# Scan and output stages of a two-layer image block: two sets of loads issued from ScalarE's queue, one addition given to VectorE, the last product cut into column halves

## The diff under test

In the scan, the loads of rates and of first visits are issued by ScalarE between its own work: ten transfers of rates ahead of its first copy for each of groups 0 and 1, ten before the first decays, ten before the first unit, and ten after every eighth unit; six of first visits in each batch of the second half. GpSimd no longer adds the skip term to `toff`; VectorE adds it to the result in a second operation, and the skip term has two buffers. In the output stage the projection onto the last 64 channels becomes two products of 112 tokens, on the two halves of TensorE's columns; the 128 channels come after them, without the product with the identity, and VectorE adds their residual when it empties them; ScalarE copies 128 x 112 instead of 128 x 224 and 64 x 224. Each block has three stores instead of two.

```diff
-        ds, skip = S.sb("ds", [128, NDIR, DI]), S.sb("skip", [128, DI])
+        ds, skip = S.sb("ds", [128, NDIR, DI]), S.sb2("skip", [128, DI])
...
         def additions(n):
 
             P, c = unit(n)
-            return c + 1 if P == 0 else 0
+            return c + 1 - SECOND if P == 0 and c >= SECOND else 0
+
+        def adds_after(n):
+
+            P, c = unit(n)
+            return n >= 0 and (P == 0) == (c < SECOND)
+
+        def visits(n):
+
+            return len([k for k in range(n + 1) if adds_after(k)])
...
-            def load_rates(g):
-
-                after(sp, rates_ready, g - 1)
...
-            def load_first(P, batch):
-
-                s, c, twin = batch % 2, 2 * batch, NBATCH - 1 - batch
...
             for batch in range(1, NBUF - 1):
                 for P in range(PAIRS):
                     load(P, batch)
             ahead.load_constants(sp, a)
             for batch in range(NBATCH):
-                if batch % 2 == 0 and batch // 2 + 2 < NG:
-                    load_rates(batch // 2 + 2)
                 for P in range(PAIRS):
                     if batch + NBUF - 1 < NBATCH:
                         load(P, batch + NBUF - 1)
                 if 0 <= batch - AHEAD_AT < NB:
                     ahead.load_block(sp, batch - AHEAD_AT, z_dram)
-                if MIDDLE + 1 < batch + 1 < NBATCH and batch > MIDDLE:
-                    for P in range(PAIRS):
-                        load_first(P, batch + 1)
                 if batch == MIDDLE:
                     sp.wait_ge(first_blank, PAIRS * 2)
...
 
                 P, c = unit(n)
                 wait_loaded(pool, n)
-                after(pool, added[P], additions(n) - 1)
-                pool.tensor_tensor(skip[:], buffer(u, n)[:, 0:DI], ds[:, 0], ALU.mult).then_inc(skipped, 1)
-
-            def add_skip(n):
-
-                P, c = unit(n)
-                done(pool, toff_ready, n)
-                pool.wait_ge(skipped, c + 1)
-                pool.tensor_tensor(toff[P][:], toff[P][:], skip[:], ALU.add).then_inc(added[P], 1)
+                if c >= 2:
+                    done(pool, y_ready, n - 2 * PAIRS)
+                pool.tensor_tensor(skip[c % 2][:], buffer(u, n)[:, 0:DI], ds[:, 0], ALU.mult).then_inc(skipped, 1)
 
             def add_first(n):
...
                     to_end(n + 1)
                 if P == 0 and c >= SECOND:
                     add_first(n)
-                elif P == 0:
-                    add_skip(n)
                 if P == 1 and c + 1 < SECOND:
...
                 done(pe, xdt_ready, n)
                 done(pe, m_ready, n)
-                if (n - 1) % PAIRS and (n - 1) // PAIRS >= SECOND:
-                    pe.wait_ge(visited, (n - 1) // PAIRS + 1 - SECOND)
+                if adds_after(n - 1):
+                    pe.wait_ge(visited, visits(n - 1))
                 else:
                     done(pe, y_ready, n - 1)
...
+            def load_rates(g):
+
+                after(act, rates_ready, g - 1)
+                for P in range(PAIRS):
+                    image = u_dram[0].rearrange("(w h) c -> w h c", h=SIDE)[:, :, XW:UW]
+                    c = g * CHUNKS
+                    forwards = image[:, c:c + CHUNKS] if P == 0 else image[c:c + CHUNKS].rearrange("w h c -> h w c")
+                    act.dma_start(raw[g % 2][there, P], forwards).then_inc(rates_in[g % 2], 16)
+                    for j in range(CHUNKS):
+                        act.dma_start(raw[g % 2][back, P, j], chunk(u_dram[1], P, c + j, 1)[:, XW:UW]).then_inc(rates_in[g % 2], 16)
+
+            def load_first(P, batch):
+
+                s, c, twin = batch % 2, 2 * batch, NBATCH - 1 - batch
+                act.wait_ge(stored[P][twin % 2], (stores_ahead(twin) + 1) * 3 * 16)
+                act.wait_ge(first_blank, PAIRS * 2)
+                if batch > MIDDLE + 2:
+                    done(act, y_ready, (c - 3) * PAIRS + P)
+                act.dma_start(first[P][s][there], two_chunks(first_drams[P], P, c)).then_inc(first_in[P][s], 16)
+                for j in range(2):
+                    act.dma_start(first[P][s][back, j], chunk(first_drams[P], P, c + j, 1)).then_inc(first_in[P][s], 16)
+
...
                 act.activation(e[g % 2][:, :, :, at.start:at.stop].rearrange("p x h q -> p (x h) q"),
                                diff_ps[:, t % 2, 0:len(at) * GH].rearrange("p (q x) -> p x q", q=len(at)), ACT.Exp).then_inc(e_ready, 1)
 
+            act.wait_ge(raw_blank, 4)
+            load_rates(0)
+            load_rates(1)
             take_rates(0)
+            load_rates(2)
             decays(0)
             for t in range(SLICES):
                 decays_between(t)
             take_turned(0)
             take_turned(1)
             take_rates(1)
+            load_rates(3)
             for t in range(SLICES, LEAD):
                 decays_between(t)
             for n in range(UNITS):
...
                     decays(g + 1)
                 if n % GROUP == GROUP - 2 and g + 2 < NG:
                     take_rates(g + 2)
+                if n % GROUP == GROUP - 1 and g + 4 < NG:
+                    load_rates(g + 4)
+                batch = n // (2 * PAIRS)
+                if n % (2 * PAIRS) == 1 and MIDDLE < batch < NBATCH - 1:
+                    for P in range(PAIRS):
+                        load_first(P, batch + 1)
 
         @block.vector
...
 
                 wait_stored(dve, P, c // 2)
                 mine = y[P][s][:, c % 2]
-                if P == 0 or c < SECOND:
+                if adds_after(n):
+                    dve.tensor_tensor(mine, yd_ps[:, 0:DI], toff[P][:], ALU.add).then_inc(visited, 1)
+                    if P == 0:
+                        dve.wait_ge(skipped, c + 1)
+                        more = skip[c % 2][:]
+                    else:
+                        wait_first(dve, P, c // 2)
+                        more = first[P][c // 2 % 2][:, c % 2]
+                    dve.wait_ge(visited, visits(n))
+                    dve.tensor_tensor(mine, mine, more, ALU.add).then_inc(y_ready[P], 1)
+                else:
                     dve.tensor_tensor(mine, yd_ps[:, 0:DI], toff[P][:], ALU.add).then_inc(y_ready[P], 1)
-                else:
-                    dve.tensor_tensor(mine, yd_ps[:, 0:DI], toff[P][:], ALU.add).then_inc(visited, 1)
-                    wait_first(dve, P, c // 2)
-                    dve.wait_ge(visited, c + 1 - SECOND)
-                    dve.tensor_tensor(mine, mine, first[P][c // 2 % 2][:, c % 2], ALU.add).then_inc(y_ready[P], 1)
 
...
 
         t_bank = [[S.ps(f"t{s}{i}", [128, 2, LEN]) for i in range(2)] for s in range(2)]
         t_ps = [[t_bank[s][k // 2][:, k % 2] for k in range(IK)] for s in range(2)]
-        o_ps = [[S.ps(f"o{s}{k}", [c.stop - c.start, LEN]) for k, c in enumerate(CHANNELS_OF)] for s in range(2)]
+        o_ps, rest_ps = (S.ps(f"o{s}", [128, LEN]) for s in range(2)), (S.ps(f"rest{s}", [128, TOK]) for s in range(2))
...
-        sum_all, stats_ready, mv_ready, std_ready, inverted, rstd_ready, nrm_ready, turned, aff_ready, g_ready, projected, o_ready = (
-            S.sem(n) for n in ("sum_all", "stats_ready", "mv_ready", "std_ready", "inverted", "rstd_ready", "nrm_ready", "turned", "aff_ready", "g_ready", "projected", "o_ready"))
+        sum_all, stats_ready, mv_ready, std_ready, inverted, rstd_ready, nrm_ready, turned, aff_ready, g_ready, projected, rest_projected, o_ready, rest_ready = (
...
             STORE_BEHIND = NBUF + 2
 
             def store(n):
-                sp.wait_ge(o_ready, (n + 1) * KC)
-                for oc in range(KC):
-                    tokens = slice(n * LEN, (n + 1) * LEN)
-                    sp.dma_start(out[CHANNELS_OF[oc], tokens], x[rows(oc), oc, tokens]).then_inc(stored, 16)
+                sp.wait_ge(o_ready, n + 1)
+                sp.dma_start(out[0:CA, n * LEN:(n + 1) * LEN], x[:, 0, n * LEN:(n + 1) * LEN]).then_inc(stored, 16)
+                sp.wait_ge(rest_ready, n + 1)
+                for g in range(NG):
+                    sp.dma_start(out[CA:C, n * LEN + g * TOK:n * LEN + (g + 1) * TOK], rest[side(g), n]).then_inc(stored, 16)
 
...
                 after(dve, nrm_ready, n)
                 dve.scalar_tensor_tensor(out=shift[:], in0=mv[:, :, 0], scalar=-1.0, in1=rstd[n % 2][:], op0=ALU.mult, op1=ALU.mult).then_inc(rstd_ready, 1)
 
+            def residual(n):
+                mine = x[:, 0, n * LEN:(n + 1) * LEN]
...
                     gate(n - 1)
+                if n > 1:
+                    residual(n - 2)
             gate(N - 1)
+            for n in range(N - 2, N):
+                residual(n)
 
         @block.tensor
...
 
             def project(n):
                 s = n % 2
-                for oc in range(KC):
-
-                    after(pe, o_ready, (n - 2) * KC + oc + 1)
-
-                    pe.matmul(o_ps[s][oc][:], ident[rows(oc), rows(oc)], x[rows(oc), oc, n * LEN:(n + 1) * LEN], start=True, stop=False)
```

(54 more changed lines are left out.)

## What the kernel has to compute

```python
d_inner, K, R, N = 384, 4, 12, 64
xs = jnp.stack([x0, x1, x0[:, ::-1], x1[:, ::-1]], axis=2)
x_dbl = jnp.einsum('blkd,kcd->blkc', xs, x_proj_w)
dt = jax.nn.softplus(dts + dt_bias.reshape(K * R))
ys = _ssd_chunk_scan(xs_h, dt, A, Bs, Cs, R) + xs_h * Dmat      # Dmat: the skip
y = ys[:, :, 0] + ys[:, ::-1, 2] + unT(ys[:, :, 1]) + unT(ys[:, ::-1, 3])
y = (y - mu) / jnp.sqrt(var + 1e-05) * out_norm_g + out_norm_b
y = y * z
x = x + jnp.einsum('bhwd,cd->bhwc', y, out_proj_w)              # 384 -> 192 channels
# inside the scan, for each chunk:
Acum = jnp.cumsum(dt * A, axis=-1); Lmat = exp(Acum_q - Acum_s) where s <= q
Y_diag = einsum('bcqhn,bcshn,bchqs,bcshp->bcqhp', Cc, Bc, Lmat, xc * dt)
Y_off = einsum('bcqhn,bchpn,bchq->bcqhp', Cc, state_before, exp(Acum))
```

## The kernel as it stood

| | |
|---|---|
| time before, 3 runs | median 1139.46 us (1136.17 to 1152.0) |
| the profiled execution | 1135.09 us; span of its slowest core 1133.3 us |
| spans of the eight cores | 1114.3 to 1133.3 us |
| mean granted TensorE clock | 0.922 to 0.931 |
| busy over the span | PE 83%, DVE 52%, POOL 46%, ACT 46% |
| first use of the scan's rates by ScalarE | at 608.45 us, after 6.0 us of idle that a load ended |
| 640 to 760 us: VectorE's result waited for GpSimd's `toff` | 26.2 us, 17 times |
| 860 to 1000 us: VectorE's result waited for GpSimd's `toff` | 28.7 us, 9 times |
| 860 to 1000 us: GpSimd's `toff` waited for the load of `first` | 26.6 us, 7 times |
| 1000 to 1033 us, the last loads long issued | TensorE clock 1.00, DMA share 0.48 |
| output stage, 1060 to 1100 us and 1100 to 1133 us | DMA share 0.91 and 0.23, clock 0.80 and 1.00 |

### One profiled run, no edit

The page is one execution under the profiler, slowest core; times in us unless marked ns, Lnnn a source line. Parts: engine busy times, 40 slices in busy tenths (PEclk is TensorE's granted clock), DMA queues, the critical chain, the costliest instruction groups (busy, mean ns, idle before and its releaser), DMA issues. The chain is left out here.

```text
span 1133.3 us, 33756 instructions; the slowest of 8 cores (1114.3 to 1133.3 us)
## 1 busy us (share of the span) xinstructions
PE 944.1 (83%) x13774; PEld 817.9 (72%) x13774; DVE 587.5 (52%) x1004; ACT 516.0 (46%) x1125; POOL 523.2 (46%) x571
## 2 busy tenths in 40 slices
PE   2299996989896968999844999999899788898298
PEld 1277775989895955777743888888798778796176
DVE  1622221011135735888982566666567566677463
ACT  2144442434433315779853544444444334341385
POOL 2310000000005034764512999999968667688341
PEclk9999998889897978999986999999989889899599
DMA  9266687688705001243664654666645565552871
GB/s 179 79 176 190 183 199 170 224 212 204 204 2 160 1 9 65 77 152 115 187 190 115 160 136 133 163 163 174 181 109 144 161 171 142 156 165 88 198 193 49
DMA packets 152339, 163.68 MB, mean 144 GB/s; under 512 B 73801, under 2 KB 146089, under 8 KB 150122
## 3 DMA queue, kind: packets, MB, share of 16 engines
q1 hardware_dynamic: 151470, 149.31, 49.2%
q10 hardware_dynamic: 716, 12.21, 4.0%
HBM read 101.55 MB, written 66.46 MB: 148 GB/s over the span
## 5 line engine op out<-in xcount | busy, mean ns | idle before, releaser
L1675 ACT ACTIVATE sc_e<-sc_ps_diff 128x384 f32<-128x384 f32 x224 | 100.0, 503 | 220.3 <-PE sc_ps_diff L1574 219.8
L1613 PE MATMUL sc_ps_yd<-sc_xdt,sc_m 64*56 64x32 f32 x5376 | 167.3, 217 | 29.3 <-DVE sc_y L1745 24.8
L1613 PEld LDWEIGHTS sc_ps_yd<-sc_xdt,sc_m 64*56 64x56 f32 x5376 | 154.6, 132 | 45.0 <-issue 34.1
L1574 PE MATMUL sc_ps_diff<-sc_rates,kernel_span_masks 128*128 128x96 bf16 x2352 | 125.2, 211 | 3.6 <-ACT sc_e L1675 1.7
L1574 PEld LDWEIGHTS sc_ps_diff<-sc_rates,kernel_span_masks 128*128 128x128 bf16 x2352 | 108.7, 101 | 11.3 <-issue 3.2
L110 POOL TENSOR_TENSOR mo_gl<-space,mo_gh 96x1344 fp32r<-96x1344 f32 x1 | 4.4, 4393 | 229.0 <-ACT mo_gh L703 229.0
L1493 POOL TENSOR_TENSOR sc_xdd<-sc_xdt,sc_ecum 128x384 f32<-128x384 f32 x112 | 97.0, 866 | 16.0 <-issue 1.7
L1484 POOL TENSOR_TENSOR sc_xdt<-sc_u 128x384 f32<-128x384 f32 x112 | 94.4, 843 | 20.4 <-PE sc_ps_yd L1613 16.2
L1718 DVE TENSOR_TENSOR sc_m<-sc_e,sc_ps_misc 128x672 f32<-128x672 f32 x112 | 94.3, 842 | 16.0 <-PE sc_ps_misc L1582 16.0
L650 ACT COPY tp_o<-tp_ps_op 56x896 f32<-56x896 f32 x36 | 59.4, 1650 | 88.5 <-PE tp_ps_op L605 88.5
L1745 DVE TENSOR_TENSOR sc_y<-sc_ps_yd,sc_toff 128x384 f32<-128x384 f32 x84 | 46.8, 558 | 100.9 <-POOL sc_toff L1516 37.9
(11 more groups left out here) (209 smaller groups left out, 2191.9 us busy)
## 6 DMA issues: line engine op xcount, KB each, us to landing
sc_u<-u SPq DMA_DIRECT2D x56, 178.5 KB
sc_u<-u SPq DMA_DIRECT2D x112, 89.2 KB
so_y<-y SPq DMA_DIRECT2D x28, 336.0 KB, 9.5
toeplitz<-tables SPq DMA_DIRECT2D x56, 126.0 KB
gated_w<-pr_xo SPq DMA_DIRECT2D x56, 126.0 KB
gated_h<-pr_xo SPq DMA_DIRECT2D x56, 126.0 KB
bc<-space SPq DMA_DIRECT2D x14, 448.0 KB
u<-space SPq DMA_DIRECT2D x14, 448.0 KB
```

Source lines behind the costliest of these rows:

```text
L1574: ins = pe.matmul(diff_ps[:, t % 2, at * GH:(at + 1) * GH], span_masks.spans(q), rates[g % 2][:, r].rearrange("p x h -> p (x h)"), start=( ...
L1613: ins = pe.matmul(yd_ps[half * HALF:half * HALF + SIDE, cols], m_[P][rows, h], xdt[P][rows, cols], start=True, stop=True)
L1675: act.activation(e[g % 2][:, :, :, at.start:at.stop].rearrange("p x h q -> p (x h) q"), diff_ps[:, t % 2, 0:len(at) * GH].rearrange("p (q ...
```

## A guess before measuring

The prediction took GpSimd to bound the scan's first half, SyncE's queue its second, and loads the output stage's first half. Its terms summed as 1139.5 - 25 - 2 + 12 - 4 = 1120 us, range 1098 to 1141.

## Measured

New time over old: 1.0073, so slower.

The changed kernel took 1144.59 us (median of 20 runs, 1139.72 to 1179.9) beside 1137.54 us for the kernel before on the same chips: ratio 1.0073, 95% interval 1.0056 to 1.0091. It is slower by 0.7%, about 8 us. Some runs of either kernel are slow ones, in which the cores of one die show a lower granted clock; every ratio here compares the fast runs alone, so it can differ a little from the ratio of the medians.

The account below looks back on a forecast made before the run.

Parts of the forecast that it names:

- The start: Start of the scan: rates of groups 1, 2 and 3 issued around the first decays, three 5 us bursts in series; loss of 12.
- First half of the scan: GpSimd limits at 7.0 us a pair; without the addition about 6.4, with bursts about 6.9: a gain of 2 us.
- Second half: Second half of the scan: SyncE's queue sets the pace, the change takes about 12 of 33 us off it; gain of 25.
- GpSimd's operation: First half of the scan: without the addition of 1.0 us a pair, GpSimd could do 6.0 instead of 7.0 us.
- Output stage: Last blocks: TensorE loses the product with the identity, 0.56 us, and part of the 64-channel one; a gain of 4 us.
- The way to a slower kernel: Scan: TensorE loses bursts in full, 5 us in 13 groups; second half gains 10, start loses 15: about 1152 us; slower 0.08.

## Looking back

### Why the prediction was wrong

**The outcome and its main cause.** The kernel became slower by 0.7%, where 1120 us, 1.7% faster, was forecast; 1144.6 us lies outside the range of 1098 to 1141. The cause is that ScalarE issues the loads of rates ten in a row. An Exp or a copy behind them waits until the last is issued, 4.5 us before an Exp in the burst read, and TensorE runs dry: from 640 to 1040 us the Exps waited 44.1 us for issues, and TensorE's scores 19.3 us for ScalarE's copies of the turned block. Given out two at a time, the same issues on the same engine made the kernel 0.9875 of the time before instead of 1.0073, 2.0% or 22 us less, and these two waits fell to nothing and to 0.6 us. With the rates of the first four groups alone back in SyncE's queue it was 0.9969, 1.0% or 12 us less: that is the start. If the two add up, which no run tried, they are 34 us, more than what the change gains. With all rates back in SyncE's queue, and the rest as changed, the kernel took 1118.9 us, 0.9845 of the time before.

Stages below are medians of eight cores: the start goes from ScalarE's table load to the first product within a chunk, the first half from there to GpSimd's first addition of a first visit, the second half to the last product within a chunk, and the output stage to the end.

**The start: right.** Three bursts in series with the first decays were forecast to lose 12 us. From ScalarE's table load to the first product within a chunk it took 38.7 us instead of 26.8.

**First half of the scan: the loss a burst was right, the net was wrong.** A gain of 2 us was forecast, from GpSimd as the limit at 7.0 us a pair of units, then a pace without bursts of 6.4 and a loss of 2 to 3 us a burst: 28 pairs at 6.9 us, 193 us. Measured were 204.1 us before and 209.4 after. The bursts were sized right: with the rates two at a time the half took 192.2 us, so ten in a row cost 17 us, about 2.5 us for each of the seven bursts that start ahead of the middle (two kernels with the same scan differed by up to 5 us in this half, 0.7 us a burst); on one core a step of 3.28 us became 4.6 to 7.5. Their path was another one, since the forecast had looked at the two buffered slices and TensorE waited for the copies of the turned block. What was mis-sized is the pace without bursts: 192.2 us are 6.9 us a pair and not 6.4. On one core eight units took 26.7 us as a rule, 6.7 a pair, but the first eight 33.2 us, and with the rates of the first four groups in SyncE's queue these took 26.4: the issues ahead of the first unit cost there too. And GpSimd was not alone at the limit before: SyncE's queue, from 640 to 830 us, waited for nothing but 0.7 to 24.4 us, by core. The forecast had the queue as a limit of the second half only.

**Second half: the step that failed most.** A gain of 25 us was forecast, and 9.5 measured (210.5 to 201.0 us). First, 7 us are a term that the forecast put at nothing: it priced ScalarE's issues by their amount (3.1 us a pair beside 3.3 us of work) and left out that ten stand in a row. With them the half took 201.0 us, with the rates two at a time 194.2, the 194 that was forecast. Second, 8.5 us are the length before, taken as 219 us from a pace of 8.4 us a pair, where 210.5 were measured; the first half was longer by about as much, 204.1 us and not 28 x 6.96 = 195. On one core two of its steps of eight units, from unit 32 and from unit 48, took 30.2 and 30.5 us instead of 28.1 to 28.4, which is a part of it. The reason for a gain was right: SyncE's queue set the pace. At its stores it waited for results for 19.5 us between 640 and 1040 us before the change and for 153.7 us after it, and the wait of GpSimd's addition for the loads of first visits, 29.5 us before, fell to one of 3.8 us behind the middle; first before, then changed:

```profile
POOL sc_toff L1524 <- DMA sc_first<-first: 29.5, 8, 8.0
```

```profile
POOL sc_toff L1498 <- DMA sc_first<-sc_y: 3.8, 1, 3.8
```

With the rates left to SyncE, the first visits on ScalarE and both other parts of the change the second half took 194.4 us; with everything but the skip left as before, 211.2. The scans of these two kernels differ in nothing but the engine that issues the loads of first visits, so 16.8 us of this half are theirs; moving the rates as well adds nothing (194.2 us with the rates two at a time).

The Trainium skill, Perfetto Trace Analysis, "DMA Optimizations", says that balancing transfers over the engines that can issue them may help where the issuing engine looks busy and not the transfers. The trace agrees as far as SyncE's queue goes, by the 153.7 us; it also shows the bill, 4.5 us of "issue" before an Exp. The Trainium skill, DMA: Bandwidth & Descriptors, "Issuing engines are not separate DMA queues", says that issuing on several engines saves only the time that it takes to issue. The trace agrees: from 880 to 940 us the DMA share was 0.57 before and 0.61 after, so the gain is not one of the transfers themselves.

**GpSimd's operation: it was not worth a term of its own.** The forecast counted on taking 1.0 us a pair from GpSimd. Done alone, with all else as before, it gave a ratio of 1.0001 (0.9964 to 1.0038): eight units fell from 28.2 to 26.7 us at first, but SyncE's queue took 27.4 to 30.6 us to issue for eight units (one core, 627 to 828 us), so it was the next limit: the first half took 201.7 us instead of 204.1, and the second stayed at 211.2. The addition's second step on VectorE cost nothing visible.

**Output stage: wrong in size.** A gain of 4 us was forecast since TensorE's products set the last blocks. Alone the new stage gave 0.9981 (0.9956 to 1.0007), and the stage took 83.3 us instead of 84.2. TensorE's part did shrink: the products onto 64 channels took 0.80 us a block instead of 1.35, so the column halves run side by side, and the product with the identity for 128 channels, 0.56 us, is gone. The rows, before and changed:

```profile
1120.36 1.35 PE L1889 MATMUL so_ps_o<-so_gated,oi_wo 128*64 128x224 f32 x6
```

```profile
1123.27 0.80 PE L1911 MATMUL so_ps_rest<-so_gated,oi_wo 128*64 128x112 f32 x12
```

By the Trainium skill, TensorEngine Tiling (Array Packing), "Theoretical Speedup", columns of 64 or less allow up to twice the speed; the trace agrees with 1.35 / 0.80 = 1.7. But the chain of waits of the changed kernel shows what came in TensorE's place (start us, us, engine, tile):

```profile
1120.99 0.46 DVE so_gated L1877
1122.15 0.94 DVE so_stats L1852 x2
1123.60 1.39 ACT so_gated L1945 x3
1125.01 0.46 DVE so_gated L1877
```

One round, 4.02 us (1125.01 - 1120.99), runs through VectorE and ScalarE: gate, the new residual of 0.38 us between gate and moments, moments, root, affine (the chain shows of each only the part that is not overlapped, and of the residual no row). Before, TensorE's round was 4.05 us (1115.79 to 1119.84 us between two of its products with the identity). The chain that ended last, by engine, says the same: TensorE 5% of the span before, and VectorE 2%, ScalarE 2%, TensorE 1% after. That the residual's 0.38 us is what holds the new round there was argued from these rows and not shown: a kernel with the residual ahead of VectorE's scales made VectorE wait 4.2 us for TensorE in each block, and the stage took 117.6 us. A place that avoids that wait was not tried.

**The sum.** Forecast +12 - 2 - 25 - 4 = -19 us. Measured by stages +11.9 + 5.3 - 9.5 - 0.6 = +7.1 us, beside 8 us by the times. The way to a slower kernel that the prediction named, bursts lost by TensorE, was the one that came, with 2.5 us a burst in the first half instead of the 5 us that it put.

### What to carry to other kernels

Before you move issues from a full queue to a busy engine, ask two things: how long the longest unbroken run of them is, and how much work of that engine the others have in stock. Ten issues in a row, 5 us, against a stock of two slices cost 22 us in ten bursts, and the same issues two at a time left no wait of ScalarE's Exp on them. At the start of a stage, where there is no stock, issues ahead of the first useful instruction are in series with it: here 12 us. And when two limits lie close together, GpSimd at 28.2 us for eight units and a queue at 27.4 to 30.6, price the removal of one by the distance to the next; there was none here.

### What the runs showed of the hardware

- An issue of a load of 56 rows took ScalarE 0.31 to 0.5 us as a rule, much as it took SyncE (0.42 to 0.5); within the scan ten in a row took 4.3 to 7.3 us over the eight cores, and single ones up to 2.0 us.
- ScalarE's issues went on beside its work that stood ahead of them: with two at a time they began at 723.42 us, while an Exp ran from 722.90 to 723.87 us.
- The two column halves of TensorE worked side by side on 128 x 64 weights: 12 passes of 112 columns in 0.80 us, where 6 passes of 224 took 1.35 us, both in the last blocks, with a granted clock of 1.00 from 1100 to 1130 us in both kernels.
- The granted clock from 880 to 940 us was 0.86 before, with TensorE busy 50.0 of 60 us, and 0.97 in the same stretch after, with TensorE busy 55.1 us. Full speed, 1.00, is the level of 2.4 GHz, and these two lie between it and the level of 1.2 GHz.
